# An attention pass on TensorE with its small-tile groups gathered into six clusters, and the four value-gate products in one row

### What does this kernel compute?

```python
B, S, D, HEADS, HD, E = 32, 512, 256, 16, 16, 8
xn = layernorm(x)                                  # (32, 512, 256)
# attention with a decay mask, without softmax
q, k, v = (split_heads(xn @ W + b) for W, b in ((Wq, bq), (Wk, bk), (Wv, bv)))
scores = einsum('bhid,bhjd->bhij', q, k) * mask    # mask: 0.95 ** (i - j), 0 above the diagonal
attn = merge_heads(einsum('bhij,bhjd->bhid', scores, v)) @ Wo + bo
attn = group_norm(attn, groups=HEADS) * gamma + beta
# feed-forward: each expert takes its 128 best tokens of a sequence
probs = softmax(xn @ gate_w)                       # (32, 512, 8)
top_p, top_idx = top_k(probs.transpose(0, 2, 1), 128)
y = gelu(gather(xn, top_idx) @ w1) @ w2 * top_p[..., None]
out = x + attn + scatter_add(y, top_idx)
```

### Which lines change?

Only the order of calls in TensorE's pass changes. The second `inter` and the first `values` follow the first `inter` directly; the four `value_gate` products follow in one row; then comes `group_sums`; `scores` 2 and 3 are followed by two `values`, then both `turn_keys`, three `values`, both `turn_x`. No operation is added, removed or resized, and the other engines' programs stay as they are.

```diff
                 if has(b):
                     inter(b, par, 0)
+                    inter(b, par, 1)
+                    values(b, par, 0, 0)
                 if has(f):
-                    value_gate(b, f, 0)
-                if has(b):
-                    inter(b, par, 1)
-                if has(f):
-                    value_gate(b, f, 1)
+                    for t in range(TT):
+                        value_gate(b, f, t)
                 if has(a):
                     group_sums(b, a)
...
-                if has(b):
-                    values(b, par, 0, 0)
-                if has(f):
-                    value_gate(b, f, 2)
                 if has(b):
                     scores(b, par, 2)
                     scores(b, par, 3)
                     values(b, par, 0, 1)
-                if has(f):
-                    value_gate(b, f, 3)
-                if has(b):
                     values(b, par, 1, 0)
                 if has(f):
                     turn_keys(f, fp, 0)
+                    turn_keys(f, fp, 1)
                 if has(b):
                     values(b, par, 1, 1)
-                if has(f):
-                    turn_keys(f, fp, 1)
-                if has(b):
                     values(b, par, 2, 0)
+                    values(b, par, 2, 1)
                 if has(l):
                     turn_x(b, l, 0)
-                if has(b):
-                    values(b, par, 2, 1)
-                if has(l):
                     turn_x(b, l, 1)
                 if has(b):
                     values(b, par, 3, 0)
```

### Where does the old version spend its time?

The page is one execution under the profiler, slowest core; times in us unless marked ns, Lnnn a source line. Parts: engine busy times, 40 slices in busy tenths (PEclk is TensorE's granted clock), DMA queues, the critical chain, the costliest instruction groups (busy, mean ns, idle before and its releaser), DMA issues.

```text
span 2277.4 us, 81411 instructions
## 1 busy us (share of the span) xinstructions
PE 2199.7 (97%) x34252; PEld 2034.8 (89%) x34252; DVE 1525.3 (67%) x3103; ACT 1390.5 (61%) x2553; POOL 1277.5 (56%) x2012
## 2 busy tenths in 40 slices
PE   6999999999999997999999999999999999999998
PEld 5777777777777776999999999999999999999998
DVE  3555555566666656997777776776776776776775
ACT  5555556655556654665666666666666666666664
POOL 4444444444555544764656676666666666666553
PEclk9999999999999998999999999999999999999999
DMA  3232222222222321242323333323333333332332
GB/s 123 68 95 87 86 78 78 77 88 94 87 78 78 96 74 61 57 88 44 57 45 78 64 46 72 71 46 74 69 47 76 65 47 80 61 49 48 54 50 35
DMA packets 129368, 157.72 MB, mean 69 GB/s; under 512 B 11008, under 2 KB 118656, under 8 KB 129024
## 3 DMA queue, kind: packets, MB, share of 16 engines
q0 software_dynamic: 49152, 67.14, 18.2%
q1 hardware_dynamic: 79872, 85.54, 11.8%
HBM read 85.53 MB, written 67.11 MB: 67 GB/s over the span
## 4 chain that ended last, share of the span: by engine, by line
PE 53%; POOL 1%; issue 0%; DVE 0%; ACT 0%; DVEq 0%; POOLq 0%
PE attn L1781 27%; PE scores L1700 17%; PE front L1700 7%; PE front L1690 2%; POOL out L720 0%; POOL out L800 0%; DVE rows L211 0%; DVE topi L207 0%; DVE top L202 0%; DVE hidden L1265 0%; DVE xs_lo L1235 0%; ACT y L951 0%; DVE rows L223 0%; POOL scatter_idx L700 0%; PE scores L232 0%
## 5 line engine op out<-in xcount | busy, mean ns | idle before, releaser
L1781 PE MATMUL attn<-w_hi,g_hi 128*128 128x256 f32 x2048 | 571.3, 279 | 0.2
L1781 PE MATMUL attn<-w_lo,g_hi 128*128 128x256 f32 x2048 | 565.5, 276 | 0.0
L1781 PE MATMUL attn<-w_hi,g_lo 128*128 128x256 f32 x2048 | 565.4, 276 | 0.0
L989 ACT ACTIVATE hidden<-hidden 128x512 f32<-128x512 f32 x384 | 235.8, 630 | 259.4 <-DVE hidden L1265 259.2
L1781 PEld LDWEIGHTS attn<-w_hi,g_hi 128*128 128x128 f32 x2048 | 384.7, 188 | 0.7 <-DVE g_lo L1276 0.4
L1781 PEld LDWEIGHTS attn<-w_lo,g_hi 128*128 128x128 f32 x2048 | 384.7, 188 | 0.0
L1781 PEld LDWEIGHTS attn<-w_hi,g_lo 128*128 128x128 f32 x2048 | 384.4, 188 | 0.0
L1700 PE MATMUL scores<-xs_hi,w_hi 128*128 128x256 f32 x1280 | 356.4, 278 | 11.1 <-DVE xs_lo L1235 8.7
L1700 PE MATMUL scores<-xs_hi,w_lo 128*128 128x256 f32 x1280 | 355.3, 278 | 0.0
L1700 PE MATMUL scores<-xs_lo,w_hi 128*128 128x256 f32 x1280 | 355.0, 277 | 0.0
L1276 DVE TENSOR_TENSOR g_lo<-hidden,g_hi 128x512 fp32r<-128x512 f32 x512 | 340.5, 684 | 9.3 <-ACT g_hi L993 6.7
(11 more groups left out here) (182 smaller groups left out, 5154.8 us busy)
## 6 DMA issues: line engine op xcount, KB each, us to landing
x<-in_x SPq DMA_DIRECT2D x32, 512.0 KB, 4.6
w_stage<-in_w SPq DMA_DIRECT2D x16, 1024.0 KB
xn_rows<-xn SPq DMA_DIRECT2D x32, 512.0 KB, 3.1
res<-in_x SPq DMA_DIRECT2D x32, 512.0 KB, 3.8
out<-res SPq DMA_DIRECT2D x32, 512.0 KB
xg<-xn_rows,step_idx POOLq DMA_INDIRECT x256
out<-y,scatter_idx POOLq DMA_INDIRECT x128
out<-res,scatter_idx POOLq DMA_INDIRECT x128
```

The costliest lines, as they stand in the source:

```text
L989: act.activation(own(q, p), src, ACT.Gelu).then_inc(g_ready, 1)
L1781: last = pe.matmul(yb[k % 2][:, 0:D], g_[:, m, cols], w, start=start and m == first and i == 0, stop=end, skip_group_check=True)
```

### How long did it take before?

| what | value |
|---|---|
| time, median of 3 runs | 2319.09 us (2282.57 to 2320.07) |
| the profiled execution's own time | 2279.31 us |
| its span in the profile | 2277.4 us |
| TensorE matmul busy | 2199.7 us (97%) |
| VectorE, ScalarE, GpSimd busy | 67%, 61%, 56% |
| TensorE busy in 400 to 600 us (passes) | 194.06 of 200 us |
| granted clock there | 1.00 |

### What did the forecast say?

TensorE's in-order row, 97% busy, was taken to bound the passes. Waits of 1.15 us a pass against 1.0 us won made it some 5 us slower: 2320 us, range 2270 to 2332.

### Faster or slower?

Change in run time: +0.96%.

The kernel with the new order took 2303.61 us (median of 4 runs, 2301.72 to 2309.59); the ratio to the kernel before is 1.0096, with a 95% interval of 1.0074 to 1.0119: some 22 us slower, and within 2%. Some executions of these kernels take about 45 us longer, which the traces that caught one show in the untouched expert stage (1440 to 1448 us from its first product on, in place of 1398 to 1402); the ratios leave them out, and the median of 2319.09 us for the kernel before came from such an execution (undisturbed it takes about 2283 us).

The account below looks back on a forecast made before the run.

Parts of the forecast that it names:

- The gain of fewer changes between small and full tiles: TensorE's pass: small groups go from eleven to six, saving five round trips of 0.2 us, 1.0 us a pass.
- The three data waits: TensorE's pass: new waits for the group sums' copy, a value-product bank and masking, together losing 1.15 us a pass.
- Scores 2: Follows the group sums at once and waits for VectorE's copy: 0.7 us in place of 0.2, losing 0.5 us.
- The third value-gate product: Waits until ScalarE has copied out its bank; with the handoff 0.15 us lost a pass.
- Values of chunk 2 wait for masking: Values (2, 0), with fewer products ahead, arrive before masking (2.36 us long) is done and wait 0.5 us.
- that gain and waits made up the sum: TensorE's pass: 1.15 us lost against 1.0 us won, some 5 us slower in all; within 2% had chance 0.88.
- The danger named: GpSimd's group-norm chain starts late, scaling and transposed inputs follow: another 0.8 us a pass, about 2345 us; over 2% slower 0.06.

### Why was the prediction right in direction and short in size?

The prediction was 2320 us, some 5 us slower than before, within 2%. The time of 2303.61 us lies in its range of 2270 to 2332, and the change stayed within 2%; but it cost 22 us, not 5. That 2320 us came so near was luck: the 5 us were added to a median of 2319.09 us, while the executions from which the 22 us are measured take about 2283 us.

**The gain of fewer changes between small and full tiles: right.** Gathering the small groups was put at five round trips of 0.2 us, 1.0 us a pass. The four value-gate products took 3.63 us in four places before (0.93, 0.84, 0.93 and 0.93 us to the start of what follows) and take 3.15 us in one row (454.10 to 457.25), a wait of 0.11 us told below included, so that 0.59 us are saved; the two pairs of transposes take 1.02 and 1.03 us where they took 1.17 and 1.16, 0.28 us saved; the state products with the first values save 0.14 us in a pass without a stop. That is 1.01 us. The Trainium skill ("TensorEngine Tiling (Array Packing)", Key Properties) says that a change of tiling mode drains TensorE. The trace agrees, with 0.23 us in place of 0.12 between the first two full-tile matmuls behind a small group.

**The three data waits: all there, and smaller than forecast.** Scores 2 starts 0.53 us after the group sums, where values used to start after 0.21: 0.32 us lost, forecast 0.5. The third value-gate product loses 0.11 us (a step of 0.23 between its first two matmuls), forecast 0.15. Values of chunk 2 wait for masking: the group before them needs 0.38 us but 0.80 pass until they start, 0.42 us lost, forecast 0.5. (The two groups then take 1.04 us, not 0.79, but the one step of 0.26 us in them, at 462.30 us, lies at a block boundary of the code.) That is 0.85 us where 1.15 were forecast. Gain and waits alone would have made the kernel some 5 us faster (0.16 us in each of 31 passes), not slower. The least times of the reordered stretch come out nearly level, 12.31 us against 12.24, though each pass of the new order holds a delay at a block boundary of the code.

**The step that failed: that gain and waits made up the sum.** The prediction set three new waits against the saved changes of tile size, took TensorE's row as going on almost without a wait, and put nothing for the arrival of the engine's own code. The trace before the change already held 45 stops, 21.8 us, that no data explains. TensorE's instructions arrive in blocks of 256, one about every 3.8 us while it waits for them, and a block that lies in a row of small groups is used up in about 1.6 us. Between small groups, the full-tile products, 0.12 to 0.23 us for each matmul and its load, used to cover the loading. The new order takes away that cover: value-gate product 4 no longer stands between the values behind scores 2, and the first values stand directly behind both state products.

**The main cause of the measured loss is this loading of code.** Stops at block boundaries rose from 45 with 21.8 us to 74 with 53.7 us up to the first expert product, 31.9 us more, beside a start of that product 33.9 us later. Idle time counts a stop too small, as the matmul before it still counts as busy for some 0.2 us. Counted by how much later the matmul behind a boundary starts than is usual between the same two lines (0.05 us or more, waits for data left out), the boundaries cost 34 us before and 73 us after: 39 us more, of which gain and waits give back the 5 us. With the front half of the change alone the same count gives 29 us more, beside a start 28.5 us later. That the stops are block boundaries was shown by adding 128 instructions at the start of TensorE's program: all but three of 76 stops moved by half a block, and the time stayed at 2302.6 and 2305.3 us. With the group sums put back ahead of the third value-gate product their wait vanished, 10 us came back (1.0053 in place of 1.0096, some 5 us of uncertainty on either), and 12 us stayed, though the least time of the reordered stretch was then 11.93 us, below the 12.24 of the old order: what stayed is not in the waits for data. With the front half of the change alone (state products, value-gate row, group sums) the kernel took 2304.0 and 2305.0 us, the whole loss; with the back half alone (the transposes gathered) one execution took 2282.4 us, no loss, but no gain either.

**The danger named, that the group-norm chain on GpSimd starts late and pushes the pass, came in part.** The copy ends later, and ScalarE's scaling waited 0.51 us for the chain in the pass shown:

```profile
462.53 0.81 ACT L878 ACTIVATE o<-o,gn_b,gn_s 128x512 f32<-128x512 f32 x1 [0.51 <-POOL gn_b L595]
```

None of TensorE's larger waits after the change names what follows it (transposed outputs or inputs), so it cost nothing that shows.

**What stays open.** The profiled executions say 30 us and the timed ones 22 us (three of the four after took 2301.7 to 2303.8 us); with the back half alone the profiled one shows 18.9 us more stops while the timed one is level. How long a stop lasts thus differs between executions, and the split of the 22 us into stops and waits is good to perhaps 10 us. Leaving out half of the value products in both orders did not narrow it: the stops fell to 6.3 and 2.8 us, but the new order stayed 15 us behind, as the values then waited 27.3 us for masking, against 1.9 us in the old order.

### What carries over to other kernels?

Count instructions, not only microseconds, where small matmuls stand in a row: where 256 instructions of an engine run in less time than its blocks of code take to arrive (3.8 us here), the row is bound by code, and full-size work scattered between small groups is cover, not waste. A stop that the profile puts down to no engine, inside a call without a wait, is worth counting modulo 256. And before work of one kind is gathered, list which round trips (a copy, a mask, a bank) the scattered work was covering; here they took back most of the gain (0.85 of 1.01 us a pass).

### What was not expected of the hardware?

TensorE's code came only one block ahead: a load began 1.0 us or more after TensorE went on into the block loaded before it, took a median of 1.0 us, and could be used 1.2 to 1.7 us after its end. In the passes loads are 3.9 us apart in the median before the change, hardly above the closest spacing, so that stage was near this limit already (45 stops); in the expert stage, with full tiles alone, they are over 9 us apart, and neither trace has a stop at a block boundary there.
